# A two-layer graph network: three tiny GpSimd operations per edge chunk left out between indirect DMAs

### What is the reference?

```python
h = relu(layernorm(x))
x = x + L0(h, edges)      # max, min, mean, std of messages per destination, three scalings, two linear maps
h = relu(layernorm(x))
x = x + L1(h, edges, edge_attr)   # mean of edge attributes per destination, then a two-layer MLP

# within L0
m = concatenate([h[dst], h[src]]) @ W_pre.T + b_pre
agg = [segment_max(m), segment_min(m), mean, std]
scaled = [agg, agg * log_deg, agg / log_deg]
out = (concatenate([h, scaled]) @ W_post.T + b_post) @ W_lin.T + b_lin
```

### What does the change do?

In the kernel before, `go` issues one addition of a 128x1 column on GpSimd ahead of each chunk's first gather, again between its second and third tile, and ahead of each chunk's first scatter. The first and the last of them carry the waits for `e_mixed` and `e_out`. After the change the additions are gone, and the two waits stand on their own in the same places. `e_paused` counted only the additions.

```diff
-    pause_go = sb("pause_go", [P, 3])
...
-            def go(n, c, name, count):
-                if name:
-                    pool.wait_ge(sem(name), count)
-                if c >= 1:
-                    pool.wait_ge(sem(f"e_paused{n}"), c)
-                pool.tensor_tensor(pause_go[:, n:n + 1], eps_col[:], eps_col[:], ALU.add).then_inc(sem(f"e_paused{n}"), 1)
-
...
                     pool.wait_ge(sem("e_turned_d"), c - 3)
-                go(0, c, "e_mixed" if c >= 4 else None, TILES * (c - 3))
+                    pool.wait_ge(sem("e_mixed"), TILES * (c - 3))
                 gather_tile(c, 0)
                 gather_tile(c, 1)
-                go(1, c, None, 0)
                 gather_tile(c, 2)
                 gather_tile(c, 3)
...
-                go(2, c, "e_out", c + 1)
+                pool.wait_ge(sem("e_out"), c + 1)
                 for j in range(TILES):
```

### What does the profiler show before the change?

How to read it: one execution, slowest core, us unless ns; L and a number is a source line. 1 busy time by engine, 2 the same in 40 slices (tenths; PEclk the granted TensorE clock), 3 DMA queues, 4 the chain that set the end, 5 groups by cost and what they waited for, 6 DMA issues and landing times.

```text
span 1610.4 us, 34363 instructions
## 1 busy us (share of the span) xinstructions
PE 1407.7 (87%) x8403; PEld 1204.0 (75%) x8403; DVE 1287.6 (80%) x4180; ACT 1160.2 (72%) x2812; POOL 1094.9 (68%) x1134
## 2 busy tenths in 40 slices
PE   2899999999999739988979798879888999988895
PEld 2789999999999628767767686667777777767684
DVE  5899999999999629877868686768878788877792
ACT  1799999999999627766767676657666677756672
POOL 1677787777877653865767686665868687756633
PEclk9799999999999959999999998989999999999998
DMA  2455555555556623433333333333333334423300
GB/s 85 149 205 206 203 208 202 198 206 202 208 204 214 229 72 99 110 97 94 108 97 112 95 118 96 90 102 98 116 98 118 102 118 113 127 84 104 108 29 16
DMA packets 128441, 210.95 MB, mean 131 GB/s; under 512 B 19710, under 2 KB 66041, under 8 KB 128394
## 3 DMA queue, kind: packets, MB, share of 16 engines
q1 hardware_dynamic: 106442, 162.88, 31.1%
q0 software_dynamic: 21952, 47.55, 9.8%
HBM read 123.96 MB, written 90.27 MB: 133 GB/s over the span
## 4 chain that ended last, share of the span: by engine, by line
PE 56%; issue 13%; POOL 10%; another core or an unknown queue 7%; DVE 7%; ACT 3%; DMA 2%; SPq 1%; DVEq 0%; POOLq 0%; ACTq 0%
PE bank L548 12%; PE bank L557 6%; PE bank L582 4%; PE bank L586 4%; PE bank L583 4%; POOL hs L423 3%; POOL y L457 3%; PE bank L669 3%; POOL rows L423 3%; PE bank L567 3%; PE bank L568 3%; PE bank L569 3%; PE bank L531 3%; PE bank L539 3%
## 5 line engine op out<-in xcount | busy, mean ns | idle before, releaser
L582 PE MATMUL bank<-comb_lo,agg_hi 128*128 128x384 f32 x784 | 280.8, 358 | 42.7 <-ACT bank L862 37.3
L586 PE MATMUL bank<-comb_hi,agg_lo 128*128 128x384 f32 x784 | 268.6, 343 | 2.3 <-issue 1.8
L423 POOL DMA_INDIRECT rows<-table,index x196 | 228.9, 1168 | 60.8 <-issue 60.8
L583 PE MATMUL bank<-comb_hi,agg_hi 128*128 128x384 f32 x784 | 268.5, 343 | 1.3 <-issue 1.2
L457 POOL DMA_INDIRECT y<-nout,index x196 | 214.0, 1092 | 54.5 <-issue 54.5
L423 POOL DMA_INDIRECT hs<-table,index x196 | 208.0, 1061 | 45.4 <-issue 40.9
L390 POOL TENSOR_TENSOR runs<-rows,b_all 128x512 f32<-128x512 f32 x98 | 125.9, 1285 | 113.3 <-DVE rows L1063 113.3
L548 PE MATMUL bank<-w_sb,nut 128*128 128x128 f32 x1568 | 201.4, 282 | 0.8 <-ACT nut L779 0.7
L548 PEld LDWEIGHTS bank<-w_sb,nut 128*128 128x128 f32 x1568 | 183.6, 192 | 20.0 <-issue 11.1
L1136 DVE SCALAR_TENSOR_TENSOR part<-bank,factor,rows 128x128 f32<-128x128 f32 x196 | 66.9, 341 | 159.4 <-remote 91.7
L582 PEld LDWEIGHTS bank<-comb_lo,agg_hi 128*128 128x128 f32 x784 | 151.1, 193 | 56.9 <-ACT bank L862 44.8
(11 more groups left out here) (174 smaller groups left out, 3762.7 us busy)
## 6 DMA issues: line engine op xcount, KB each, us to landing
table<-rows SPq DMA_DIRECT2D x98, 512.0 KB, 3.4
nx<-in_x SPq DMA_DIRECT2D x98, 256.0 KB, 2.9
y<-nout SPq DMA_DIRECT2D x98, 256.0 KB
inv<-inv_row SPq DMA_DIRECT2D x49, 256.0 KB
keepm<-keepm_row SPq DMA_DIRECT2D x49, 256.0 KB
attr<-in_edge_attr SPq DMA_DIRECT2D x48, 256.0 KB
keep<-keep_row SPq DMA_DIRECT2D x49, 128.0 KB
reset<-reset_row SPq DMA_DIRECT2D x49, 128.0 KB
```

The lines of the kernel that those rows point to most:

```text
L423: pool.indirect_dma_start(out=to[:, s, j, :], out_offset=None, in_=of, in_offset=bass.IndirectOffsetOnAxis(ap=column(which, c, j), axis=0) ...
L582: pe.matmul(acc[:, 0:SCALERS * P], hi, w_lo, start=False, stop=False, skip_group_check=True)
L583: pe.matmul(acc[:, 0:SCALERS * P], hi, w_hi, start=False, stop=False, skip_group_check=True)
L586: mm = pe.matmul(acc[:, 0:SCALERS * P], lo, w_hi, start=False, stop=(a == SD), skip_group_check=True)
```

### What were the times without the change?

| | before |
|---|---|
| median of 3 | 1606.05 us (1603.42 to 1616.83) |
| profiled execution: time, span | 1612.18 us, 1610.4 us |
| TensorE matmul busy | 1407.7 us (87%) |
| VectorE busy | 1287.6 us (80%) |
| ScalarE busy | 1160.2 us (72%) |
| GpSimd busy | 1094.9 us (68%) |
| granted TensorE clock | 0.951 of full speed |
| DMA, mean over the span | 131 GB/s |

### Faster or slower?

The kernel after the change is slower: 1691.01 us as the median of 10 runs (1649.05 to 1716.91), against 1614.33 us for the kernel before (10 runs, 1592.89 to 1644.18). The fastest run after the change is slower than the slowest before it. That execution took 1681.52 us with a span of 1679.7 us, 69.3 us more than the profiled one before, and the mean granted clock of TensorE fell from 0.951 to 0.933 of full speed.

The account below looks back on a forecast made before the run. GpSimd and VectorE were taken to be late by turns in the edge stage; about 25 us off GpSimd's row, a quarter to a third on the path, gave 6 to 8 us, taken as 5: 1601 us (1588 to 1614).

Parts of the forecast that it names:

- That the additions cost GpSimd time: Edge stage, GpSimd's row: removing the additions between indirect DMAs saves about 0.18 us each, about 25 us at most.
- The mean of 308 ns of an addition: GpSimd, 620 to 1580 us: mean over 137 small operations, used to price the saving at 0.18 us each.
- what VectorE waits for: Edge stage: VectorE's 88.9 us of remote waits were taken as gathered rows, so GpSimd and VectorE take turns being late.
- saving of 25 us in GpSimd's row: Edge stage: most that removing the additions frees on GpSimd, from (0.31 + 0.17 - 0.30) = 0.18 us each.
- a quarter to a third of the path: Chain of waits, 600 to 1600 us: share given to gathers and scatters, turning 25 us into 6 to 8 us.
- the unknown queue's 8.7%: Chain of waits, 600 to 1600 us: counted with gathers and scatters (13.6%) and the gather's transfer (2.6%), a quarter together.
- the shift itself: Edge stage: waits stay, so no transfer may start earlier than before by more than about 0.4 us.
- The rival named in the forecast: GpSimd's row: closer indirect DMAs each take some 0.1 us longer, 59 us, a third on path: 1621 us; no separate chance.

### Why was the prediction wrong?

The forecast was 1601 us (1588 to 1614), a gain of 5 us, with 0.08 for a loss of over 1%. Measured was 1691.01 us against 1614.33 us, a ratio of 1.033 (1.0225 to 1.0435).

- **The main cause.** TensorE's results reach ScalarE and VectorE late when they fall in a run of indirect DMAs that GpSimd issues without a pause, and without the three additions more of that lateness stood in the way. Between 640 and 1600 us the idle times of this kind rose from 197.7 to 317.2 us, and those of ScalarE ahead of the turned rows (`hdt`) from 39.5 to 100.8 us with single ones of 16.4 us. The profiled span grew by 69.3 us. Of the signals of TensorE that ended a wait after the change, 51 of the 77 whose matmul ended during such a run rose over 1.5 us late, and 6 of the 48 others. With the scatters left out of the changed kernel the idle times fell to 43.1 us, and the kernel took 1492.84 us against 1690.76 us of the kernel before on the same chip. That run removes the scatters' transfers too, so it speaks for the run of DMAs as a whole and not for its issue alone. Cutting most mask loads to an eighth instead left 259.7 us of the idle times. Why the run meets TensorE's work less favourably without the additions was argued, and not shown.
- **That the additions cost GpSimd time** was right. It was busy 53.7 us less after the change, and its waiting for the mixed rows rose from 154.1 to 258.1 us. The mean of 308 ns of an addition was a fair basis, but the time that came free turned into waiting.
- **The step that failed: what VectorE waits for.** The forecast read VectorE's 88.9 us of waits for a remote event as waits for gathered rows, and from it took GpSimd to be late a quarter of the time. The recorded times of the semaphores show that each of these waits was ended by one of TensorE, and none by a DMA. `hdt`, `nh2t` and `nut` on ScalarE show the same remote releaser and wait for no DMA, and in one case ScalarE started 17.8 us after TensorE's transposes had ended by their rows. "remote" stood for a release that the profile couldn't assign; the forecast assigned it to the nearest DMA. So the saving of 25 us in GpSimd's row was priced at a quarter to a third of the path, counting the unknown queue's 8.7% as GpSimd's, and a gain of 5 us was forecast where 69.3 us were lost in the profiled span.
- **The step that was missing: the shift itself.** The forecast put a start earlier by at most 0.4 us at nothing. But shifts of this size matter: on one chip, one addition alone ahead of the gather gave 1689.14 us, in the middle 1689.23 us, ahead of the scatter 1732.52 us, an empty operation in all three places 1647.14 us, and all three additions 1600.52 us. So no single place carries the loss. A gather started 3.2 us later, without additions, took the idle times ahead of the turned rows from 100.8 to 14.6 us, moved part of them elsewhere, and the kernel took 1704.15 us. The kernel before, additions and all, took 1682.02 us with the same later gather, against 1609.18 us without it on that chip. So where GpSimd's run lies against TensorE's work changes which results are late.
- **The rival named in the forecast**, indirect DMAs that each take 0.1 us longer, is not it: the means of the scatter and of the `hs` gather fell from 1092 and 1061 ns to 1020 and 1022 ns over the whole span, and only that of the `rows` gather rose, from 1168 to 1228 ns, which is 12 us over its 196 DMAs.
- **The clock** followed. The mean granted clock fell from 0.951 to 0.933, and TensorE's busy time rose by 26.0 us for the same matmuls; without scatters it was 0.967. Around the idle time of 16.3 us the clock was full at 1446 to 1450 us. It was 0.62 from 1455 to 1464 us, where TensorE waited for ScalarE, and 0.58 for the 4 us after it, where TensorE was busy again. So part of the loss is the idle time's echo.

What stays open: by which path a run of indirect DMAs delays TensorE's signals, whether by its issue or by its transfers, and whether the matmuls really end by the modelled times. It is argued from repeated patterns, and not shown, that the kernel before lies in a favourable rhythm. For it speaks that one wait more makes it slow, and that on another chip it took 1690.76 us unchanged.

### What carries over to other kernels?

When many idle times end with a release that the profile can't name, look at what the waiting operation reads and when its producer ended, before giving the wait to a DMA. Where GpSimd issues a dozen indirect DMAs a step beside dense TensorE work, look for such late releases, and try fewer DMAs even if GpSimd often waits: leaving out four of twelve took 198 us off on one chip (1690.76 to 1492.84 us), though their work was then missing from the output. An operation that seems to cost only its own 0.3 us may hold a rhythm, so measure its removal on more than one chip.

### What was not expected of the hardware?

- A result of TensorE can be seen by ScalarE 17.8 us after its matmul's modelled end, with GpSimd issuing indirect DMAs until 2.1 us before it; with the scatters left out the longest such delay was 4.2 us.
- The Trainium skill warns in VectorE: DVE Perf Modes, "The TRN2 errata — SBUF-src ops pay a fixed extra latency per instruction", that signals sent at a high rate by one engine can lock up another, and advises to space them. The runs here show long delays and no lock-up; that this is the same mechanism is not shown by any run.
- Only TensorE's signals were seen late: in eleven traces, from 640 to 1600 us, no wait ended with a semaphore of VectorE, ScalarE or GpSimd that rose over 1.5 us after its operation's end.
- The same program differed by 5 to 6% between chips: the kernel before took 1600.52 and 1609.18 us on two of them and 1690.76 us on a third, each in seven runs.
